# Layer-norm statistics of a recurrence collected once, ahead of the second layer, and one group's products and features moved in program order

**Profiler page.** The page is one execution under the profiler, slowest core; times in us unless marked ns, Lnnn a source line. Parts: engine busy times, 40 slices in busy tenths (PEclk is TensorE's granted clock), DMA queues, the critical chain, the costliest instruction groups (busy, mean ns, idle before and its releaser), DMA issues.

```text
span 523.9 us, 9098 instructions
## 1 busy us (share of the span) xinstructions
PE 451.5 (86%) x2698; PEld 323.3 (62%) x2698; DVE 363.7 (69%) x974; ACT 271.4 (52%) x646; POOL 308.3 (59%) x293
## 2 busy tenths in 40 slices
PE   0899977899999999999997058949997989899975
PEld 0898977788798898989995023315352534345333
DVE  4997888121654564565766775776998899897971
ACT  0324684557676677567645026724673747555300
POOL 6100004755576777677721779798989898766600
PEclk9999998799999999999999557969998999999995
DMA  8895000139486376372412110101010101000001
GB/s 188 215 307 153 2 1 21 46 104 312 155 225 180 106 205 197 107 192 67 68 41 72 50 51 0 46 16 31 29 37 26 41 20 41 21 1 20 10 10 42
DMA packets 57903, 45.26 MB, mean 86 GB/s; under 512 B 9632, under 2 KB 54176, under 8 KB 57856
## 3 DMA queue, kind: packets, MB, share of 16 engines
q1 hardware_dynamic: 53312, 35.37, 22.9%
q0 software_dynamic: 4544, 9.32, 8.2%
HBM read 35.17 MB, written 9.50 MB: 85 GB/s over the span
## 4 chain that ended last, share of the span: by engine, by line
PE 55%; POOL 22%; DVE 9%; issue 9%; ACT 2%; DMA 1%; SPq 1%; ACTq 0%; POOLq 0%; DVEq 0%
PE psum L712 13%; PE psum L723 13%; POOL w_sb L503 11%; POOL xg_all L531 5%; PE psum L806 5%; PE psum L575 3%; PE psum L576 3%; POOL rstd L514 2%; PE psum L810 2%; PE psum L677 2%; PE psum L699 2%; PE psum L597 2%; DMA x_all<-in_x 1%; POOL toep L531 1%; PE psum L663 1%
## 5 line engine op out<-in xcount | busy, mean ns | idle before, releaser
L457 POOL DMA_INDIRECT xt<-rows,source x62 | 60.6, 978 | 73.4 <-DVE source L1279 44.7
L503 POOL DMA_INDIRECT w_sb<-slots_out,pos x64 | 65.1, 1017 | 26.8 <-issue 26.8
L712 PE MATMUL psum<-xT,mid 128*128 128x256 f32 x312 | 76.0, 388 | 1.2 <-ACT mid L959 0.7
L723 PEld LDWEIGHTS psum<-w_sb,mid 128*128 128x128 f32 x624 | 75.7, 192 | 1.9
L723 PE MATMUL psum<-w_sb,mid 128*128 x624 | 75.8, 275 | 0.0
L959 ACT ACTIVATE mid<-psum,b_sb 128x256 f32<-128x256 f32 x156 | 61.4, 477 | 6.0 <-PE psum L712 2.3
L712 PEld LDWEIGHTS psum<-xT,mid 128*128 128x128 f32 x312 | 57.6, 195 | 8.4 <-issue 2.1
L1333 DVE TENSOR_TENSOR xt<-psum,xt 128x256 f32<-128x256 f32 x31 | 13.2, 424 | 68.2 <-PE psum L723 67.9
L575 PE MATMUL psum<-big 128*128 128x128 f32 (+5 forms) x224 | 47.0, 293 | 12.8 <-POOL big L414 11.8
L1405 DVE TENSOR_TENSOR toep<-psum,xn_all 128x1024 f32<-128x1024 f32 x32 | 38.8, 1219 | 21.0 <-PE psum L810 13.8
L576 PE MATMUL psum<-big 128*128 128x128 f32 (+2 forms) x224 | 45.2, 285 | 0.0
(11 more groups left out here) (213 smaller groups left out, 981.2 us busy)
## 6 DMA issues: line engine op xcount, KB each, us to landing
big<-impulse_responses SPq DMA_DIRECT2D x3, 2048.0 KB, 8.3
toep<-impulse_responses SPq DMA_DIRECT2D x3, 2048.0 KB, 11.8
w_sb<-in_w SPq DMA_DIRECT2D x8, 512.0 KB, 8.3
xn_all<-impulse_responses SPq DMA_DIRECT2D x2, 2048.0 KB
slots_out<-xt SPq DMA_DIRECT2D x7, 512.0 KB, 3.7
x_all<-in_x SPq DMA_DIRECT2D x4, 512.0 KB, 6.3
rows<-xn_all SPq DMA_DIRECT2D x4, 512.0 KB, 5.7
out_x<-mid SPq DMA_DIRECT2D x8, 256.0 KB, 2.3
```

Source lines behind the costliest of these rows:

```text
L457: pool.indirect_dma_start(out=xt(j)[:, q, :], out_offset=None, in_=xn_dram.ap(), in_offset=bass.IndirectOffsetOnAxis(ap=source[:, MQ * j + ...
L503: pool.indirect_dma_start(out=dst[:, t, :], out_offset=None, in_=slots_out.ap(), in_offset=bass.IndirectOffsetOnAxis(ap=pos[:, k, t:t + 1] ...
L712: last = mm(bank[h][:, MW * c:MW * c + MW], w1s[:, j % 2, f:f + P], xT[:, j % 2, :], start=True, stop=True)
L723: last = mm(bank[2 + j % 2][:, P * q:P * q + P], hT[:, j % 2, c, P * q:P * q + P], w2_sb[:, bass.ds(e, 1), c, :].rearrange("p a d -> p (a ...
```

**Old kernel.**

- median of 3 runs: 525.45 us (524.99 to 529.76)
- the profiled execution's own time, and its span: 525.76 us, 523.9 us
- mean granted TensorE clock: 0.936
- PE / DVE / ACT / POOL busy over the span: 86% / 69% / 52% / 59%
- chain that ended last: PE 55%, POOL 22%, DVE 9%, issue 9%

**Reference program.**

```python
xn = _layernorm(x)
x = x + L0_attn(xn) + L0_ffn(xn)       # L0_attn ends in: (y - mu) * rsqrt(var + 1e-5) * gamma + beta
xn = _layernorm(x)
# L1_attn, per chunk of rows, H = 16 heads of DH = 8:
Q, K, V = feature(xn @ Wq), feature(xn @ Wk), xn @ Wv      # feature(a) = a + 1 where a > 0, else exp(a)
Z = 1.0 / (einsum('bhtd,bhtd->bht', Q, cumsum(K, axis=1)) + 1e-6)
out = causal_dot_product(Q, K, V) * Z                      # Q[t] @ sum over s<=t of K[s]^T V[s]
x = x + (out @ Wo + bo) + (gelu(xn @ U1 @ V1 + b1) @ U2 @ V2 + b2)
```

**Modification.** The statistics of groups 2 to 7 of the recurrence rows are taken by DVE in two pieces, before the first and before the second group's expert rows are added, and their inverse roots in one block after `denominator(0)`. `roots` is 4 columns wide everywhere, and its wait for `s_yn_ready` is gone; `scaled_ahead` waits once for the new block instead. In POOL's order the products of group 1 and the roots of group 2 now come ahead of the fetches of groups 3 and 4. In DVE's order `feature(1, 0)` and `feature(1, 1)` come ahead of `summed(2)`.

```diff
--- before.py
+++ after.py
@@ -229,6 +229,7 @@
         s_conv_ready = sem("conv_ready")
         s_back_done = sem("back_done")
         s_yn_ready = sem("yn_ready")
+        s_y_spread = sem("y_spread")
         s_rbd_ready = sem("rbd_ready")
         s_h_done = sem("h_done")
         s_h_ready = sem("h_ready")
@@ -509,7 +510,6 @@
                 chain.mark(pool.tensor_scalar(ve12[:, 0:w], mv12[:, 0:w, 1], 1e-5, None, ALU.add))
                 if m > 1:
                     pool.wait_ge(s_n_ready, GT * m)
-                    pool.wait_ge(s_yn_ready, min(m, GROUPS - 2))
                 chain.wait()
                 chain.mark(pool.tensor_tensor(rstd12[:, 0:w], ve12[:, 0:w], minus_half[:, 0:w], ALU.pow))
                 chain.wait()
@@ -542,16 +542,22 @@
             gather(2 * GT + 1)
             outer(0, 0)
             outer(0, 1)
-            roots(1, 3 * GT)
+            roots(1, GT)
             outer(0, 2)
             outer(0, 3)
             gather(2 * GT + 2)
             gather(2 * GT + 3)
+            outer(1, 0)
+            outer(1, 1)
+            roots(2, GT)
+            outer(1, 2)
+            outer(1, 3)
             gathers(3)
-            for n in range(1, GROUPS):
+            gathers(4)
+            for n in range(2, GROUPS):
                 m = n + 1
                 if m < GROUPS:
-                    roots(m, 2 * GT if m + 2 < GROUPS else GT)
+                    roots(m, GT)
                 for q in range(GT):
                     outer(n, q)
                 if m + 2 < GROUPS:
@@ -1012,12 +1018,13 @@
                     nc.scalar.activation(xn[:, m % 2, q, :], x_all[:, GT * m + q, :], ACT.Identity, scale=rstd12[:, q:q + 1],
                                          bias=nmr[:, q:q + 1]).then_inc(s_n_ready, 1)
 
-            def scaled_ahead(g, at):
-
+            def scaled_ahead(g):
+
+                act.wait_ge(s_y_spread, 1)
                 for q in range(GT):
                     t = GT * g + q
-                    last = nc.scalar.activation(y_all[:, t, :], y_all[:, t, :], ACT.Identity, scale=rstd12[:, at + q:at + q + 1],
-                                                bias=nmr[:, at + q:at + q + 1])
+                    last = nc.scalar.activation(y_all[:, t, :], y_all[:, t, :], ACT.Identity, scale=rstd[:, t:t + 1],
+                                                bias=m1[:, t:t + 1])
                 last.then_inc(s_yn_ready, 1)
 
             def rows_out(n):
@@ -1066,7 +1073,7 @@
                 if m < GROUPS:
                     scaled(m)
                     if g < 0:
-                        scaled_ahead(2, GT)
+                        scaled_ahead(2)
                 if n < GROUPS:
                     if g >= 0:
                         hidden_out(n, 1)
@@ -1080,7 +1087,7 @@
                         evicted(m, q)
                     low_rank_out(m)
                     if m + 2 < GROUPS:
-                        scaled_ahead(m + 2, 2 * GT if g < 0 else GT)
+                        scaled_ahead(m + 2)
 
 
         @block.vector
@@ -1445,22 +1452,36 @@
                 v.tensor_tensor(yo[g % 2].rearrange("p (q d) -> p q d", q=GT), bank[6][:, :].rearrange("p (q d) -> p q d", q=GT),
                                 x_all[:, GT * g:GT * g + GT, :], ALU.add).then_inc(s_out_ready, 1)
 
-            def collected(m, ahead):
+            def collected(m):
 
                 dve.wait_ge(s_x_added, 2 * m + 2)
                 for q in range(GT):
                     last = v.bn_stats(stats[:, q, :], x_all[:, GT * m + q, :])
-                for i, g in enumerate(ahead):
-                    for q in range(GT):
-                        last = v.bn_stats(stats[:, GT * (i + 1) + q, :], y_all[:, GT * g + q, :])
                 last.then_inc(s_bn_ready, 1)
 
-            def spread_of(m, w):
+            def recurrence_stats(a, z):
+
+                for t in range(a, z):
+                    last = v.bn_stats(stats[:, t, :], y_all[:, t, :])
+                chain.mark(last)
+
+            def recurrence_roots():
+
+                chain.wait()
+                for t in range(2 * GT, TILES):
+                    last = v.bn_aggr(mv[:, t, :], stats[:, t, :])
+                chain.mark(last)
+                chain.wait()
+                rest = slice(2 * GT, TILES)
+                inverse_root(rstd[:, rest], mv[:, rest, 1], 1e-5)
+                v.scalar_tensor_tensor(out=m1[:, rest], in0=mv[:, rest, 0], scalar=-1.0, in1=rstd[:, rest], op0=ALU.mult, op1=ALU.mult).then_inc(s_y_spread, 1)
+
+            def spread_of(m):
 
                 dve.wait_ge(s_bn_ready, m)
                 if m > 1:
                     dve.wait_ge(s_norm_ready, m - 1)
-                for q in range(w):
+                for q in range(GT):
                     last = v.bn_aggr(mv12[:, q, :], stats[:, q, :])
                 last.then_inc(s_mv_ready, 1)
 
@@ -1489,6 +1510,7 @@
             centred(1, GT)
             chain.wait()
             joined(1, GT)
+            recurrence_stats(2 * GT, 5 * GT)
             outputs(0, 0)
             dve.wait_ge(s_x_added, 1)
             outputs(0, 1)
@@ -1496,13 +1518,13 @@
             layer_norm(lambda q: x_all[:, q, :], GT, mv8, rstd8[:, 0:GT], 1e-5)
             for q in range(GT):
                 v.tensor_scalar(xn[:, 0, q, :], x_all[:, q, :], mv8[:, q, 0:1], rstd8[:, q:q + 1], ALU.subtract, ALU.mult).then_inc(s_n_ready, 1)
+            recurrence_stats(5 * GT, TILES)
             outputs(1, 0)
             dve.wait_ge(s_x_added, 3)
             outputs(1, 1)
 
             def summed(m):
 
-                ahead = (m + 2,) if m + 2 < GROUPS else ()
                 xs = x_all[:, GT * m:GT * m + GT, :]
                 ys = y_all[:, GT * m:GT * m + GT, :]
                 dve.wait_ge(s_yn_ready, m - 1)
@@ -1513,27 +1535,31 @@
                 outputs(m, 0)
                 dve.wait_ge(s_x_added, 2 * m + 1)
                 outputs(m, 1)
-                collected(m, ahead)
-                spread_of(m, GT + GT * len(ahead))
+                collected(m)
+                spread_of(m)
 
             feature(0, 0)
-            collected(1, (2, 3))
+            collected(1)
             feature(0, 1)
-            spread_of(1, 3 * GT)
+            spread_of(1)
             key_sums(0)
             weigh(0)
             denominator(0)
+            recurrence_roots()
             read_out(0, 0)
             read_out(0, 1)
             fold(0, 0)
             fold(0, 1)
+            feature(1, 0)
+            feature(1, 1)
             summed(2)
             for g in range(GROUPS):
                 n, m = g + 1, g + 2
                 front = n < GROUPS
                 if front:
-                    feature(n, 0)
-                    feature(n, 1)
+                    if g:
+                        feature(n, 0)
+                        feature(n, 1)
                     key_sums(n)
                     weigh(n)
                 read_out(g, 2)
```

**Outcome.** Run time went up by 0.87%.

The changed kernel took 531.45 us (median of 17 runs, 530.57 to 532.52) against 525.89 us for the kernel before (17 runs too): a ratio of 1.0087, 95% interval 1.0066 to 1.0107. It is slower. The ratio counts every run, and four of the 17 of the kernel before took 529.8 to 530.9 us; the medians alone are 5.6 us apart, 1.06%. The profiled execution took 532.52 us with a span of 530.8 us, against 525.76 and 523.9 us.

The account below looks back on a forecast made before the run. POOL was taken to set the second layer's pace until 447.5 us, then PE. About 8.7 us removed, less 3.3 us of added waits, left a net gain of about 5.4 us: 520.0 us, between 516.0 and 524.5.

Parts of the forecast that it names:

- old wait: POOL's 0.84 us wait for DVE at 368 us, said to go since group 2 and its statistics come earlier.
- What sets the pace: From the second layer's start until waits go over to PE at 447.5 us, POOL works with hardly a gap.
- The statistics taken ahead: 24 instructions in two pieces on DVE, said to fit its idle 2.53 and 2.39 us before the fetched rows.
- What is removed: On POOL's path: narrower roots, shorter additions ahead of the power and a wait for DVE, together about 8.7 us.
- The root of 12 columns: On POOL, one root narrowed to 4 columns, its power from 3.11 to 1.04 us, gives back 2.1 us.
- the four of 8 columns: On POOL, four roots narrowed to 4 columns give at most 1.4 us each, taken as 1.2: 4.8 us.
- all additions: On POOL, the addition ahead of the power shrinks with the narrower roots, taken as 1 us in all.
- What is added: POOL's new waits ahead of group 1's first product, 1.5 us, and ahead of roots(2), 1.8: 3.3 us.
- priced at 4.4 us: DVE's block: 24 aggregations 1.8 us, short chain 2.6; holds up group 0's read-out and ScalarE's next work.
- the 1.8 predicted: POOL's idle time ahead of roots(2), which needs the sums of group 2: 1.8 us.
- The other side: Block and late features hold POOL some 10 us, PE and DVE can't follow: 528 us; slower by over 1%: 0.08.
- Neutral swap: Swapping POOL's fetches and products costs it nothing beyond the waits and gives DVE and PE a lead for group 2.

**Why the prediction was wrong.**

**The main cause.** The prediction said 520.0 us, between 516.0 and 524.5; the changed kernel took 531.45 us against 525.89, by the ratio of all runs 0.87% more. The cause is the new order of POOL's program. It moves the eight fetches of group 3, some 10 us of work that needs nobody's result, behind the products of group 1, and so POOL stands still while others prepare its next inputs: 6.01 us ahead of the first product and 5.04 ahead of roots(2), 11.05 in all. Some 7 us of these are in turn time for which POOL's own products held DVE's instructions, as worked out below. Apart, the two halves of the change go opposite ways. With the statistics collected early but POOL's and DVE's orders left as before, the kernel took 517.78 us, 8.1 less; with the orders changed alone it took 532.36 us, 6.5 more. Added up that would be 1.6 us less; together they take 5.6 us more. Counted in POOL's stretch, from its first fetch to the last product before the chain goes over to PE, the two halves together take 7.0 us more than their sum. Of these, 4.4 are waits: DVE's block of inverse roots for groups 2 to 7 costs POOL nothing where the eight fetches cover it, and where they don't, the waits are 11.05 us instead of the 6.68 of the orders alone. Another 0.84 is an old wait that each half takes away and that can go only once, 1.1 are POOL's inverse roots, and 0.7 is left over in fetches and products.

**What sets the pace: right.** POOL was said to set the pace of the second layer until the chain goes over to PE. From its first fetch to that point the changed kernel needs 162.86 us against 157.24, and behind it 76.1 against 76.4. The whole loss lies in POOL's stretch.

The statistics taken ahead were said to fit into two idle stretches of DVE, 2.53 and 2.39 us. They did: they took 2.42 and 2.41, and the additions of fetched rows behind them began 11.7 and 21.6 us after the first fetch, against 11.7 and 21.5 in the kernel before.

**What is removed: the sum right for the statistics alone, too high for both together, and its parts wrong.** The sum was 8.7 us. With the statistics alone the stretch shrank by 7.95 us. In the changed kernel the six blocks of inverse roots gave back 5.1 us instead of the 7.8 with the statistics alone, and the old wait its 0.84; roots(2) as a whole became longer, 3.6 us against 2.7. Width was priced from rows that differ in more than width. Timeline of POOL in the kernel before:

```profile
344.62 1.67 POOL L514 TENSOR_TENSOR rstd<-ve,minus_half 128x8 f32<-128x8 f32 x1 [0.17 <-POOL ve L509]
```

The power of 8 columns takes 1.67 us here, and 2.46 only where an instruction of DVE with both inputs in SBUF is running when it begins; that of 4 columns takes 1.04, and 1.80 in the changed kernel beside such an instruction. So 8 columns less 4 is some 0.65 us and not 1.4. The root of 12 columns gave back 1.3 us with the statistics alone, where 2.1 were taken for its power, and the four of 8 columns 6.4, where 4.8 were taken for theirs, and 1 us for all additions; with DVE's new timing these disturbances fell away as well. That the sum came out was luck.

**What is added: the step that failed.** It said that POOL idles "1.5 us ahead of the first product and 1.8 ahead of roots(2): 3.3 us", and that "swapping fetches and products is otherwise neutral for POOL". The waits were 6.01 and 5.04 us, 11.05 together. Two things were missed, with one reason behind both: while a product of POOL runs, instructions of DVE with both inputs in SBUF, and two small ones of the block, are held until it ends.

- The block was priced at 4.4 us (1.8 and 2.6). Put where no product runs, it took 4.4. In the changed kernel it runs beside two products and took 8.1: instructions of 0.18 us took 1.63 and 2.36. ScalarE waited 5.61 us for it, and behind ScalarE the eviction of group 1's projections. With the block's work left out, POOL's first wait fell from 6.01 to 1.69 us, and the time to 526.6 us.
- The second wait is for the sums of group 2, which stand behind both halves of group 1's features on DVE. The second half, feature(1, 1), and the first instruction of the sums, the product with gamma, take 0.69 and 0.68 us alone; in the changed kernel they took 1.78 and 2.93, 3.3 us more, and 5.04 less 3.3 is 1.7, about the 1.8 predicted. With the orders alone the feature took 5.54 us beside two products; with POOL's roots moved ahead of these products, and nothing else changed, it took 0.69.

Of the 7.75 us by which the waits were underestimated, 3.7 of the block and 3.3 of the second wait are this hold: 7.0. That these arrive in full in the waits is worked out, not measured by itself. A block of 4.4 us would by that have left a first wait of 2.3 us. With all its work left out the wait fell by 4.3, of which 1.5 is TensorE at half its clock after an idle stretch of 5.93 us, so part of what the block cost came by way of the clock. By this estimate the change would without the hold have gained some 1.4 us (5.6 less 7.0).

The kernel before shows the hold as well, had one looked: its scan took 2.64 us beside a product and 1.23 alone. Timeline of DVE:

```profile
316.50 2.64 DVE L1416 TENSOR_TENSOR_SCAN etab<-scan_mask,xn_all 128x512 f32<-128x512 f32 x1
...
340.91 1.23 DVE L1416 TENSOR_TENSOR_SCAN etab<-scan_mask,xn_all 128x512 f32<-128x512 f32 x1
```

The Trainium skill, on the page "SBUF — State Buffer", section "Who interferes with whom", has it as a rule: an instruction of VectorE with two inputs in SBUF contends with a GpSimd instruction that reads SBUF, one in a 2-port mode contends with any, and the loser waits for the whole instruction. The traces agree, and in both directions: POOL's power of 4 columns, begun at 350.78 us beside DVE's instruction of 350.64, which has two inputs in SBUF, takes 1.80 us instead of 1.04. The read-out, with one of its inputs in PSUM, takes 1.21 us beside a product, as it does alone. The timelines of the changed kernel, of POOL and then of DVE:

```profile
353.16 4.87 POOL L531 TENSOR_TENSOR big<-xn_all,etab 128x1024 f32<-128x1024 f32 x2
```

```profile
350.64 1.02 DVE L1427 TENSOR_TENSOR etab<-xn_all,etab 128x512 f32<-128x512 f32 x1
...
353.97 1.21 DVE L1412 TENSOR_TENSOR toep<-psum,xn_all 128x1024 f32<-128x1024 f32 x1
355.21 1.22 DVE L1419 TENSOR_REDUCE big<-toep 128x128 f32<-128x1024 f32 x1
356.35 0.54 DVE L1438 RECIPROCAL z<-z 128x64 f32<-128x64 f32 x1
356.93 1.66 DVE L1444 TENSOR_TENSOR big<-big,z 128x512 f32<-128x512 f32 x1
```

Of DVE's rows from 353.97 us on, the first three, with at most one input in SBUF, run at their usual length. The fourth has both inputs there and takes 1.66 us, to 0.56 us behind the product's end at 358.03; in the last group, when POOL is done, it takes 0.69. The two small instructions of the block that were held, 1.63 and 2.36 us, have a single input; by the rule of the Trainium skill they would be in a 2-port mode, which no row here shows.

**The other side: right in kind.** The strongest way to a slower kernel was put as a hold of POOL of some 10 us by the block and the late features, with 528 us. The hold was 11.05 us, and the time 3.4 us above the 528, as the roots also gave back less. It was taken for unlikely, at 0.08 for slower by over 1%, for want of a price for the hold; the measured 0.87% falls just inside the 0.42 given to a change within 1%. The other half of that way, that DVE and PE can't follow a shorter cycle of POOL, didn't come true: with the statistics alone POOL's cycle fell from about 24.7 us to 23.0 (its roots began at 366.1, 389.1, 412.1 and 435.1 us), and both followed.

**Neutral swap: wrong.** With the orders alone, and so without the block, it cost 6.5 us. In the changed kernel with the sums of group 2 put ahead of group 1's features the second wait went, the first grew to 7.60 us, and the kernel took 529.0 us. In each of the variants tried with the new order of POOL's program POOL waits here, 6.7 to 8.0 us in all where the changed kernel has 11.05. The new order does not lack a good sequence on DVE so much as independent work on POOL. Of the fetches only the eight of group 3 changed places with the products; those of group 4 stood behind them before as well. Whether moving four of the eight would do wasn't tried.

**What to carry to other kernels.**

Transfers that need nobody's result are filler. On an engine that sets the pace they belong exactly where its next input is still being made, and moving them behind that input turns the filler's time into waiting. Before small instructions are priced by their length alone, look at what the neighbouring engine runs at that moment, since here an instruction of 0.2 us took 2.4 us and everything behind it shifted. The same holds for reading a price out of a trace: two rows that differ in width can differ by such a hold as well. When a change has two halves, price each against the other half's order of work; here one alone gained 8.1 us, and both lost 5.6.

**What the runs showed of the hardware.**

- By the times of the trace a waiting instruction of DVE can be passed by a second instruction of POOL: with the orders alone feature(1, 1) took 5.54 us, the length of two products (4.88 us) and its own, though it was waiting when the second began. In the changed kernel the same feature got through after one product, in 1.78 us, and there the second product took 2.89 us instead of 2.45. What decides between the two isn't shown.
- The first layer is the same in these kernels, yet POOL's first fetch began between 287.65 and 291.70 us in the traces, and the kernel without the block's work spread over 6.3 us in 10 runs. Differences of 1 or 2 us between such kernels are better read from the stretch concerned than from the whole time.
- In the changed kernel PE idled 5.93 us ahead of the transposes of group 1. Its granted clock, 1.00 (2.4 GHz) before, was 0.50 (1.2 GHz) from 332 to 338 us, against 1.00 in the kernel before from 324 to 340. The transposes took 1.11 us instead of 0.60, and the eviction of the four projections that stand behind them 4.1 us instead of 3.4. With the statistics alone the same happened, after 6.16 us of idling, and cost nothing, as the fetches covered it.
- On POOL the power of 4 columns takes 1.04 us and that of 8 columns 1.67; where a two-input instruction of DVE is running when they begin, they take up to 1.88 and 2.46.
